# Tree node scores with the node matrix as weights, and the normalised rows written straight into the scatters' rooms

**Profile.** How to read it: one execution, slowest core, us unless ns; L and a number is a source line. 1 busy time by engine, 2 the same in 40 slices (tenths; PEclk the granted TensorE clock), 3 DMA queues, 4 the chain that set the end, 5 groups by cost and what they waited for, 6 DMA issues and landing times. The chain is left out here.

```text
span 1521.6 us, 28722 instructions
## 1 busy us (share of the span) xinstructions
PE 1371.1 (90%) x9498; PEld 1104.5 (73%) x9499; DVE 681.8 (45%) x2224; ACT 648.4 (43%) x1450; POOL 501.6 (33%) x559
## 2 busy tenths in 40 slices
PE   5999998999999999979999899977577988888798
PEld 3567765699999997647776699974355776766687
DVE  4566744400000003547773500025952655458785
ACT  3255542244444442226665344434344444435462
POOL 3455551022222221033321122215317734433530
PEclk9799999999999999959999999997889999999899
DMA  9600004556655664010010755630035877110000
GB/s 286 177 2 16 16 16 144 165 191 202 210 192 195 202 206 124 12 35 25 26 35 17 249 190 195 209 112 1 1 140 179 270 227 218 53 56 1 6 23 28
DMA packets 114496, 176.91 MB, mean 116 GB/s; under 512 B 20795, under 2 KB 91085, under 8 KB 113753
## 3 DMA queue, kind: packets, MB, share of 16 engines
q1 hardware_dynamic: 104223, 147.40, 30.6%
q0 software_dynamic: 10176, 28.24, 5.2%
HBM read 136.21 MB, written 39.35 MB: 115 GB/s over the span
## 5 line engine op out<-in xcount | busy, mean ns | idle before, releaser
L1530 ACT ACTIVATE kT<-ps,b_sb 128x128 f32<-128x128 f32 x312 | 114.6, 367 | 155.8 <-PE ps L1649 134.7
L778 ACT ACTIVATE wbuf<-ps 128x512 f32<-128x512 f32 (+1 forms) x256 | 123.6, 543 | 86.0 <-PE ps L1059 85.6
L1649 PEld LDWEIGHTS ps<-qT,wbuf 128*128 128x128 f32 x1248 | 145.4, 192 | 3.9 <-issue 1.9
L1649 PE MATMUL ps<-qT,wbuf 128*128 128x128 f32 x1248 | 145.7, 275 | 1.7 <-issue 1.7
L1659 PE MATMUL ps<-L0f_second,kT 128*128 x624 | 141.1, 379 | 0.0
L282 POOL TENSOR_TENSOR sm<-sm,mhalf 128x4 f32<-128x4 f32 (+1 forms) x40 | 43.2, 1079 | 256.5 <-DVE sm L277 256.5
L1659 PEld LDWEIGHTS ps<-L0f_second,kT 128*128 128x128 f32 x624 | 115.5, 190 | 14.1
L1059 PE MATMUL ps<-nmT_r,sel_r 32*128 32x256 f32 (+1 forms) x512 | 111.2, 430 | 0.0
L827 DVE CUSTOM_DVE_ANT_0 ps<-ps,ts 128x128 f32<-128x128 f32 (+1 forms) x256 | 83.1, 389 | 46.4 <-PE ps L1035 46.4
L830 DVE TENSOR_REDUCE nmax<-ps 128x2 f32<-128x512 f32 x128 | 80.2, 682 | 34.4 <-PE ps L1035 34.4
L2051 ACT ACTIVATE kT<-ps,b_sb 128x128 f32<-128x128 f32 x152 | 55.5, 367 | 72.9 <-PE ps L2132 62.8
(11 more groups left out here) (469 smaller groups left out, 3110.8 us busy)
## 6 DMA issues: line engine op xcount, KB each, us to landing
wbuf<-in_L_w SPq DMA_DIRECT2D x66, 1024.0 KB, 9.7
tree_rows<-rt SPq DMA_DIRECT2D x3, 3151.0 KB, 22.1
prob<-tree_rows SPq DMA_DIRECT2D x69, 137.0 KB
tree_outputs<-probT SPq DMA_DIRECT2D x69, 128.0 KB, 3.3
L0f_second<-in_L_w SPq DMA_DIRECT2D x8, 1024.0 KB, 8.8
ts<-in_L_b SPq DMA_DIRECT2D x58, 128.0 KB, 3.1
wbuf<-in_L_rec SPq DMA_DIRECT2D x3, 2048.0 KB, 10.8
expert_rows<-xs SPq DMA_DIRECT2D x16, 256.0 KB, 2.2
```

Source lines behind the costliest of these rows:

```text
L778: act.activation(PT[:, k, :, q0:], ps[:, a_bank("ST", b, k), :].rearrange("p (h s) -> p h s", h=2)[:, :, q0:], ACT.Exp, scale=scale).then_ ...
L1530: act.activation(hs[:, f, :], hidden(f), func, bias=b1_sb[:, v, f:f + 1]).then_inc(h_in, 1)
L1649: ins = pe.matmul(hidden(f), first[v][:, kk, f * P:(f + 1) * P], xgT[:, kk, :], start=(kk == 0), stop=(kk == KD - 1))
```

**Starting point.**

| | before |
|---|---|
| time, median of 3 | 1518.66 us (1518.52 to 1526.67) |
| profiled execution | 1523.46 us |
| its span | 1521.6 us |
| PE busy | 1371.1 us, 90% |
| DVE busy | 681.8 us, 45% |
| ACT busy | 648.4 us, 43% |
| POOL busy | 501.6 us, 33% |
| mean granted clock | 0.953 |

**Computes.**

```python
x = x + jnp.tanh(g_xattn[2]) * _L2_xattn_ref(_layernorm(x, axis=-1), ...)
x = x + jnp.tanh(g_ffn[2]) * _L2_ffn_ref(_layernorm(x, axis=-1), ...)

def _fff(x, node_w, node_b, w1, b1, w2, b2):      # once each for q, k, v
    cur = jnp.zeros((N,), jnp.int32)
    for _ in range(DEPTH):
        pw = node_w[cur]
        score = jnp.einsum('nd,nd->n', xf, pw) + node_b[cur]
        cur = 2 * cur + 1 + (score >= 0).astype(jnp.int32)
    leaf = cur - N_NODES
    ...
```

**Patch.** The node matrix, padded with zeros to 64 columns, becomes the weights (`node_col`); the blocks of xnT are the moving side, two blocks side by side in one bank. The scores of blocks 0 and 1 are computed in the linear attention stage, between the last two turns; those of blocks 2 and 3 at the start of the trees stage. ScalarE copies them out, TensorE transposes them, and VectorE adds the biases in two operations where there were eight. The normalised rows are no longer got back by a product: ScalarE writes them in the linear attention stage into the rooms of the scatters, with waits for the readers of what lay there, and TensorE transposes them from there.

```diff
-        strip = sb("strip2", [P, P + 2 * NGATE_OF[2]])
+        node_col = sb("node_col", [P, KD, P // 2])
...
-        def gate_rows(pe, i, g_in, r_full):
-
-            g = NGATE_OF[i]
-            for t in range(NT):
-                if t >= 8 and t % 4 == 0:
-                    pe.wait_ge(g_in, 2 * (t // 4 - 1))
-                tile = slice(t * P, (t + 1) * P)
-                pe.matmul(ps[:, t % 8, 0:P + g], xnT[:, 0, tile], strip[:, g:], start=True, stop=True)
-                pe.matmul(ps[:, t % 8, P + g:2 * (P + g)], xnT[:, 1, tile], strip[:, 0:P + g], start=True, stop=True).then_inc(r_full, 1)
...
+        def node_scores(pe, pair):
+
+            for k in range(KD):
+                for i in range(2):
+                    blk = 2 * pair + i
+                    ins = pe.matmul(ps[i * P // 2:(i + 1) * P // 2, pair, :], node_col[:, k, :], xnT[:, k, blk * BLK:(blk + 1) * BLK],
+                                    start=(k == 0), stop=(k == KD - 1))
+            return ins
+
+        stage_flat = stage[:, :, :].rearrange("p k t -> p (k t)")
+
+        def x_row(i):
+            if i < NT - 2:
+                return vbuf[:, i * ROW:(i + 1) * ROW]
+            return stage_flat[:, (i - NT + 2) * ROW:(i - NT + 3) * ROW]
...
@@ linear attention, ScalarE @@
                     def turned(blk):
-                        nrm[blk % 2].result_on_act(act, blk // 2, 0, lambda t: xs4[blk % 2][:, t, :], x_of(blk))
+                        act.wait_ge(pre, min(2 * blk + 3, 2 * NB - 1))
+                        act.wait_ge(poison, 1)
+                        nrm[blk % 2].result_on_act(act, blk // 2, 0, lambda t: x_row(blk * 4 + t)[:, 0:D], x_of(blk))
@@ linear attention, TensorE @@
-                            transpose_pair(pe, 7 - u, xs4[blk % 2][:, 2 * u:2 * u + 2, :]).then_inc(n_full, 1)
+                            for k in range(KD):
+                                for t in range(2):
+                                    ins = pe.transpose(ps[:, 7 - u, k * SEQ + t * P:k * SEQ + (t + 1) * P],
+                                                       x_row(blk * 4 + 2 * u + t)[:, k * P:(k + 1) * P], ident[:, :])
+                            ins.then_inc(n_full, 1)
...
                     turn(NB - 2)
+                    pe.wait_ge(xT_in, 4)
+                    node_scores(pe, 0)
                     turn(NB - 1)
@@ trees, VectorE @@
-                    part_of = NT // 4 * TREES * NODES
-                    nb = small[:, E1:].unsqueeze(1).broadcast_to([P, NT // 4, TREES * NODES])
-                    for q in range(4):
-                        rq = raw[:, q * part_of:(q + 1) * part_of].rearrange("p (t j) -> p t j", j=TREES * NODES)
-                        low, high = gate_halves(2, q)
-                        dve.wait_ge(r_in, 4 * q + 4)
-                        dve.tensor_tensor(rq, low, nb, ALU.add).then_inc(gate_in, 1)
-                        dve.wait_ge(gate_in, 2 * q + 1)
-                        dve.tensor_tensor(rq, rq, high, ALU.add).then_inc(gate_in, 1)
-                    dve.wait_ge(gate_in, 8)
+                    raw_of = raw.rearrange("p (h j u c) -> p h j u c", h=2, j=2, u=4)
+                    nb = small[:, E1:].unsqueeze(1).unsqueeze(1).broadcast_to([P, 2, 4, TREES * NODES])
+                    for pair in range(2):
+                        dve.wait_ge(r_full, 2 + pair)
+                        scores = ps[:, 4 + pair, :].rearrange("p (u j c) -> p j u c", u=4, j=2)[:, :, :, 0:TREES * NODES]
+                        dve.tensor_tensor(raw_of[:, pair], scores, nb, ALU.add).then_inc(gate_in, 1)
+                    dve.wait_ge(gate_in, 2)
...
-                    dve.wait_ge(r_in, NT)
@@ trees, ScalarE @@
-                    for t in range(NT):
-                        act.wait_ge(r_full, t + 1)
-                        act.activation(x_row(t)[:, 0:D].rearrange("p (k c) -> p k c", k=KD), row_halves(2, t), ACT.Identity).then_inc(r_in, 1)
+                    act.activation(qT[:, 0, :], ps[:, 0, :], ACT.Identity).then_inc(r_in, 1)
+                    act.wait_ge(r_full, 1)
+                    act.activation(kT[:, 0, :], ps[:, 1, :], ACT.Identity).then_inc(r_in, 1)
@@ trees, TensorE @@
-                    gate_rows(pe, 2, gate_in, r_full)
+                    node_scores(pe, 1).then_inc(r_full, 1)
                     pe.wait_ge(ld_att[1], 32)
-                    pe.wait_ge(r_in, NT - 1)
-                    pe.wait_ge(gate_in, 8)
                     for m in range(KD):
                         for d in range(KD):
                             ins = pe.transpose(ps[:, 6, m * SEQ + d * P:m * SEQ + (d + 1) * P], wv3[:, d, m * P:(m + 1) * P], ident[:, :])
                     ins.then_inc(w_full, 1)
-                    pe.wait_ge(r_in, NT)
+                    for pair, rows_room in enumerate((qT, kT)):
+                        pe.wait_ge(r_in, pair + 1)
+                        for u in range(4):
+                            ins = pe.transpose(ps[:, 4 + pair, u * P:(u + 1) * P], rows_room[:, 0, u * P:(u + 1) * P], ident[:, :])
+                        ins.then_inc(r_full, 1)
...
+                    pe.wait_ge(gate_in, 2)
                     for d in range(KD):
                         for m in range(KD):
                             ins = pe.matmul(ps[:, 4, d * D:(d + 1) * D], wvT[:, m, d * P:(d + 1) * P], wo3[:, m, :], start=(m == 0), stop=(m == KD - 1))
```

More of the change, by code:

```diff
@@ L423, in _ @@
                         pool.memset(gcol[i][:, :, :], 0.0).then_inc(blank, 1)
+                    pool.memset(node_col[:, :, :], 0.0).then_inc(blank, 1)
                     pool.memset(ones, 1.0).then_inc(cst, 1)
@@ L431, in _ @@
                         nrm[blk % 2].power(pool, blk // 2, 0)
-                    g = NGATE_OF[2]
-                    pool.affine_select(out=strip[:, g:g + P], in_=ones, pattern=[[-1, P]], compare_op=ALU.is_equal, fill=0.0,
-                                       base=0, channel_multiplier=1)
                     pool.memset(rt[:, :, :, :].rearrange("p a b c -> p (a b c)"), 0.0).then_inc(cst, 1)
@@ L474, in _ @@
                     go = 0
-                    act.wait_ge(blank, 2)
+                    act.wait_ge(blank, 3)
                     for i, g in enumerate(NGATE_OF[0:2]):
@@ L478, in _ @@
                         go += g
-                    g = NGATE_OF[2]
-                    act.activation(strip[:, 0:g], gatew[:, 1, go:go + g], ACT.Identity)
-                    act.activation(strip[:, P + g:], gatew[:, 0, go:go + g], ACT.Identity)
+                    act.activation(node_col[:, :, 0:NGATE_OF[2]], gatew[:, :, go:go + NGATE_OF[2]], ACT.Identity)
                     act.mul(qbias[:, 0:2], cols[:, COLS["L0_bq"][0]:COLS["L0_bq"][0] + 2], HD ** -0.5)
@@ L2201, in phase_linear @@
             ts4 = [hbuf[:, i * 1024:(i + 1) * 1024].rearrange("p (t d) -> p t d", t=4) for i in range(2)]
-            xs4 = [hbuf[:, (2 + i) * 1024:(3 + i) * 1024].rearrange("p (t d) -> p t d", t=4) for i in range(2)]
             xb = wbuf[:, 0].rearrange("p (t d) -> p t d", t=NT)
@@ L2498, in phase_trees @@
             stepno = dec[:, :, :, :].rearrange("p a b c -> p (a b c)")[:, 0:TSTEPS]
[L2500 to L2504, removed]
             leafm_room = stage_flat[:, 2 * ROW:2 * ROW + P // 2]
```

**Estimate beforehand.** The prediction took one serial chain to bound the span: scores, VectorE routing, scatters, first row load, ring of steps. It took 7.0 us (6.0 to 6.3, plus about 1 for the clock) from 1518.66: 1511.7 us, range 1507.5 to 1516.0.

**After the run.** Faster: a run takes 0.63% less time than it did.

| | before | after |
|---|---|---|
| time, median of 10 | 1521.57 us (1518.26 to 1527.06) | 1511.62 us (1506.72 to 1516.71) |
| ratio, 95% interval | | 0.9937 (0.9919 to 0.9956): 6.7 to 12.3 us less |
| profiled execution, its span | 1523.46, 1521.6 us | 1507.62, 1505.9 us |
| PE busy | 1371.1 us | 1361.3 us |
| ACT busy | 648.4 us | 643.4 us |

The two profiled spans differ by 15.7 us.

A forecast was written before the change was run, and what follows sets the result against it.

The forecast's parts named there:

- The step that the gain reaches the end: Trees stage, routing to loaded rows: scatters, row loads, keys and values move forward with the stage's start; about 7.0 us kept.
- The step that the four moved products fill the hole: Between TensorE's last two turns: half the products fill its 3.5 us wait almost exactly, costing at most a few tenths.
- The step that prices a 512-column product: Score products on TensorE: one 512-column product costs 0.45 us at full clock, about 0.9 at clock 0.50.
- The sizes: New front of the trees stage: products, transposes, VectorE sums and handoffs together 6.3 to 6.6 us, against 12.6 before.
- the first products: Start of the trees stage: four score products take 3.5 us, or nearer 2 if the clock is up earlier.
- the twelve transposes: TensorE after the stage's score products: four for the weight about 0.9 us, eight for the scores 1.3.
- the early clock: Entering the trees stage: TensorE kept busy beforehand may raise the clock earlier, saving another 1 us or so.
- the start: Whole kernel before the change: 1518.66 us, the time from which the predicted 7.0 us gain was taken.
- strongest way to a slower kernel: Last two turns to ring: half-clock products overrun the hole, lowering the ring's clock; 9 us or more given back, 1521.

**Why the prediction held, and which terms of it were off.**

**The measured outcome and its cause.** The kernel went from 1521.57 to 1511.62 us (ratio 0.9937, 0.9919 to 0.9956). The cause is the stretch from the trees stage's first product to the first routing operation on VectorE: 12.6 us before, 4.0 after. It lies in a single chain (scores, routing, scatters, row loads, ring of steps), and 9.5 us less pass between the last turn but one (TensorE transposing the third of four blocks, just before the trees stage) and the first loaded rows (64.4 before, 54.9 after), which is the gain that the timed runs show (6.7 to 12.3).

**What the 8.6 us of the stretch are made of.** TensorE waits 3.5 us between the last two turns; the change puts four score products into this hole. With all eight score products at the start of the trees stage and the hole empty, the stretch took 7.32 us: 5.3 us come from eight products of 512 columns and two copies in place of 32 products of 173 columns and 16 copies. With four products put into the hole as well, the same work in the stage took 5.72: 1.6 us are the clock, which is at 1.00 when the stage starts if the hole is filled and at 0.50 if it is empty. The last 1.7 are the half of the products that need no longer be done in the stage. The last turn, at full clock, adds 0.8 outside the stretch. With the hole empty the kernel ran at 0.9961 of the time before (0.9945 to 0.9977), 3.5 to 8.4 us less; its trace has 5.4 us less on the way to the rows.

**The step that the gain reaches the end.** Right. The prediction argued that scatters and row loads wait for the placing and that keys and values move with the stage's start. TensorE's wait for the first rows is 5.6 us after and 5.7 before, and the way from the first routing operation to those rows 42.8 and 42.9. That it moves along so is not a matter of course: where the clock was still 0.50 in the keys (rows written directly, but score products of 45 columns), two products that the routing needs stood behind the keys, and the way grew to 45.7.

**The step that the four moved products fill the hole.** Right, and a little better than said. They took 3.64 us in a hole of 3.5, and the last turn started when ScalarE's rows were there, 5.5 us after the turn before it, as in the kernel before; the forecast of "at most a few tenths" of delay did not come, and the turn took 1.1 us instead of 1.97 since the clock had risen by then.

**The step that prices a 512-column product.** Wrong, and saved by luck, a second error. The prediction took 0.45 us from a row of eight pieces in 3.60 us. Those eight pieces are four products, each recorded as two, so a product costs 0.9 at full clock. The four score products still took 1.94, since two products that write different halves of the partitions run side by side: the trace shows two pieces at a time, and with all of them in one half it shows one, and they took 3.62. (That run also put the two in different banks; a part of the bank in this is not ruled out.) The price of 0.45 held only because a factor of two was missed in each direction. The Trainium skill, "TensorEngine Tiling (Array Packing)", section "Key Properties", says that different tiles, parts into which the array is divided, can load weights and multiply in parallel; the 1.94 against 3.62 us agrees.

**The sizes.** The stretch was forecast at 6.3 to 6.6 us, or about 1 less with an early clock, so 5.3 at best; it was 4.0. The mis-sized terms: the first products 3.5 forecast, 1.9 measured; the twelve transposes 2.2 forecast, 1.4 measured (0.49 for the weight's four, 0.87 for the scores' eight, by their starts). Both are the clock: it was up through the whole stretch (at 0.50 four transposes take about 0.9, as they did behind the 45-column products). The prediction named the early clock but gave it "another 1 or so", where the products alone gave back 1.6; and it put nothing for the last turn, which gave 0.8. So it took off 7.0 us where about 9.6 were measured. That the time itself came out within 0.1 us of 1511.7 is luck: the start was 2.9 too low (three runs of the kernel before had a median of 1518.66, ten runs 1521.57), and the gain too small by about as much.

**The slower side.** The prediction's strongest way to a slower kernel was that the products overrun the hole at half clock, delay the last turn and leave a lower clock behind. It did not come. The overrun does exist with all products in one half of the partitions: they took 5.4 us in the hole and delayed the last turn by 1.7. The gain on the way to the rows went down to 5.1 us, in part by the overrun and in part by the 2.2 us longer stretch; the clock did not stay low after it.

**What the prediction did not see.** It took the two halves of the change (rows by ScalarE, node matrix as weights) as one. The first alone is worth nothing; the second alone was not run. With the rows alone, and 45-column products for the scores, the kernel was no faster (ratio 1.0017, 1.0000 to 1.0033): the stretch grew to 14.65 us, since the clock stayed at 0.50 through it. With a filled hole before it the clock fell back within the first microsecond of the stretch, and the ratio was 1.0007 (0.9987 to 1.0027). Taking the identity columns away makes the products shorter, but TensorE then ran at half clock; with the node matrix as weights, and 512 columns of rows in each product, the clock stayed up and the freed work turned into time.

**What to carry to other kernels.**

Where few outputs are wanted from many rows, try the small matrix as the weights, with the rows streaming past in 512 columns, and put products that need up to 64 outputs in different halves of the partitions: here they ran two at a time. A hole of TensorE just ahead of a serial stretch is worth filling with work that the stretch would do anyway; here it paid twice, 1.7 us for the work and 1.6 for the clock, and 0.8 more in the turn between. When work is taken out of a TensorE stretch, read the granted clock of what is left, and of what follows it: here 32 products of 45 columns took longer than the 32 of 173 columns behind the same weight loads (14.65 us against 12.6 for the stretch), and slowed the keys behind them.

**What the runs showed of the hardware that was not expected.**

- 32 products of 45 columns, each behind its own 128-column weight load, kept the granted clock at 0.50 for 13.9 us, with TensorE recorded as busy for 2.00 of 2.00 us in windows within it; entered at 1.00, it fell to 0.50 as the fourth of them began (0.22 us a product, then 0.43). The same number of products of 173 columns came up from 0.50 to 1.00 and stayed. The Trainium skill, "TensorE: Matmul & The Clock Gate", section "What's actually happening", sets the clock by how busy TensorE has been recently; the busy time as the profile records it does not predict it here, and which part of the work counts is left open.
- The clock outlasted the gap at the barrier: at 1.00 in the last turn, 1.55 us of idle time, and 1.00 from the stage's first product on.
- A float32 product with 64 columns of weights costs as much as one with 128 (3.62 us for four against 3.60 of the keys); two that write different halves of the partitions run at once (1.94 for four). The order of the loops made no difference (1.94 both ways, two pieces at a time in both traces); why is open.
